# Query products further ahead, and a second unit of each head pair turned by DMA

### What does this kernel compute?

```python
latents = x @ W_down.T
keys = latents @ W_uk.T
values = latents @ W_uv.T
q = (x @ W_q.T).reshape(b, s, h, dh).transpose(0, 2, 1, 3)
k = keys.reshape(b, s, h, dh).transpose(0, 2, 1, 3)
v = values.reshape(b, s, h, dh).transpose(0, 2, 1, 3)
scores = jnp.einsum('bhqd,bhkd->bhqk', q, k) / jnp.sqrt(jnp.float32(dh))
scores = jnp.where(causal, scores, -jnp.inf)
attn = jax.nn.softmax(scores, axis=-1)
ctx = jnp.einsum('bhqk,bhkd->bhqd', attn, v)
return ctx.transpose(0, 2, 1, 3).reshape(b, s, h * dh) @ W_o.T
```

### What does the change do?

Query products run two pairs ahead for both token halves: the first half at steps 4, 5 and 6, the second at 9, 10 and 1. ScalarE's take of the second half is at step 2 instead of 4, the split of the first at step 7 instead of 9. Unit 6 of each pair (the seventh) goes the way of unit 1: GpSimd splits it, a DMA turns it, its context is done at step 8. Both use the same `far` buffers in turn. The DMA queue's order changes to match, and four of the six products of pair 1's second half are done ahead of step 0. In the last pair VectorE's last split comes ahead of its normalising.

```diff
--- before.py
+++ after.py
@@ -63,16 +63,18 @@
                   [(1, 2, 0), (1, 0, 3 * P)], [(1, 3, 0)]]
     HU = len(HEAD_UNITS)
     UNITS = 2 * HU
-    AFAR = 1
+    AFAR = (1, 6)
+    FARS = len(AFAR)
     CONTEXTS = {j: [j] for j in range(UNITS + 1)}
-    CONTEXTS[AFAR], CONTEXTS[AFAR + 2] = [], [AFAR, AFAR + 2]
-    TAKEN_AT = {4: (0, 0), 5: (0, 1), 8: (1, 0), 10: (1, 1)}
-    TURNED = UNITS - 1
-    ENDS = [AFAR, 4, 7, 9]
+    for u in AFAR:
+        CONTEXTS[u], CONTEXTS[u + 2] = [], [u, u + 2]
+    TAKEN_AT = {4: (0, 0), 5: (0, 1), 9: (1, 0), 10: (1, 1)}
+    TURNED = UNITS - FARS
+    ENDS = [1, 4, 6, 9]
     TURN = 3
     QUERY_BANK = 7
-    QUERY_PIECES = {6: (2, 0, 0, 2), 7: (2, 0, 2, 4), 8: (2, 0, 4, 6),
-                    1: (1, 1, 0, 2), 2: (1, 1, 2, 4), 3: (1, 1, 4, 6)}
+    QUERY_PIECES = {4: (2, 0, 0, 2), 5: (2, 0, 2, 4), 6: (2, 0, 4, 6),
+                    9: (2, 1, 0, 2), 10: (2, 1, 2, 4), 1: (1, 1, 4, 6)}
 
     Y_BANK = [0, 1, 2, 3, 4, 6, 0, 1]
     XT_BANK = [[6, 7], [4, 7]]
@@ -309,7 +311,7 @@
 
         def turned(j):
 
-            return sum(k % UNITS != AFAR for k in range(j + 1))
+            return sum(k % UNITS not in AFAR for k in range(j + 1))
 
         def score_bank(r, j):
 
@@ -345,21 +347,34 @@
                     sp.dma_start_transpose(cT[:, i, part, first:until, :],
                                            c[:, i, first:until, :].rearrange("p n c -> p (n c)")).then_inc(done, 16)
 
+            def move_queries(i, t):
+                for part, ready in enumerate((u_hi, u_lo)):
+                    sp.wait_ge(ready, i * 2 + (t + 1))
+                    for side in range(2):
+                        sp.dma_start(uc[LAT * part:LAT * (part + 1), i * 2 + side:i * 2 + side + 1, tokens(t)],
+                                     stage[LAT * side:LAT * (side + 1), part:part + 1, tokens(t)]).then_inc(u_moved[t], 16)
+
+            def turn_far(i, n):
+                sp.wait_ge(far_hi, i * FARS + n + 1)
+                sp.wait_ge(far_lo, i * FARS + n + 1)
+                if n == 1:
+                    sp.wait_ge(ctx_ps, 2 * B * i + 1)
+                elif i > 0:
+                    sp.wait_ge(ctx_ps, 2 * B * (i - 1) + 3)
+                sp.dma_start_transpose(far_pT, far_parts).then_inc(far_turned, 16)
+
+            move_queries(0, 0)
             for i in range(NP):
-                for t in range(2):
-                    for part, ready in enumerate((u_hi, u_lo)):
-                        sp.wait_ge(ready, i * 2 + (t + 1))
-                        for side in range(2):
-                            sp.dma_start(uc[LAT * part:LAT * (part + 1), i * 2 + side:i * 2 + side + 1, tokens(t)],
-                                         stage[LAT * side:LAT * (side + 1), part:part + 1, tokens(t)]).then_inc(u_moved[t], 16)
+                move_queries(i, 1)
+                if i >= 1:
+                    turn_far(i - 1, 1)
                 if i >= 2:
                     sp.wait_ge(clo_ready, B + 2 * B * (i - 1))
                     transpose_context(i - 2, 0, NB, cT_early)
-                sp.wait_ge(far_hi, i + 1)
-                sp.wait_ge(far_lo, i + 1)
-                if i > 0:
-                    sp.wait_ge(ctx_ps, 2 * B * (i - 1) + 1)
-                sp.dma_start_transpose(far_pT, far_parts).then_inc(far_turned, 16)
+                if i + 1 < NP:
+                    move_queries(i + 1, 0)
+                turn_far(i, 0)
+            turn_far(NP - 1, 1)
             sp.wait_ge(clo_ready, B + 2 * B * (NP - 1))
             transpose_context(NP - 2, 0, NB, cT_mid)
             for b in range(B):
@@ -485,20 +500,23 @@
                 pool.wait_ge(u_hi, i * 2 + 2)
                 nc.gpsimd.tensor_tensor(stage[:, 1, tokens(1)], u_raw[:, :], stage[:, 0, tokens(1)], ALU.subtract).then_inc(u_lo, 1)
 
-            def split_far(i):
-                pool.wait_ge(prob_ready, i * UNITS + AFAR + 1)
-                if i > 0:
-                    pool.wait_ge(far_turned, 16 * i)
+            def split_far(i, n):
+                at = i * FARS + n
+                pool.wait_ge(prob_ready, i * UNITS + AFAR[n] + 1)
+                if at > 0:
+                    pool.wait_ge(far_turned, 16 * at)
                 nc.gpsimd.tensor_copy(far_parts[:, 0:SEQ], far_prob).then_inc(far_hi, 1)
-                pool.wait_ge(far_hi, i + 1)
+                pool.wait_ge(far_hi, at + 1)
                 nc.gpsimd.tensor_tensor(far_parts[:, SEQ:2 * SEQ], far_prob, far_parts[:, 0:SEQ], ALU.subtract).then_inc(far_lo, 1)
 
-            split_far(0)
+            split_far(0, 0)
             for i in range(NP - 1):
                 split_second_queries(i + 1)
+                split_far(i, 1)
                 divide_context(i, 0)
-                split_far(i + 1)
+                split_far(i + 1, 0)
                 divide_context(i, 1)
+            split_far(NP - 1, 1)
             divide_context(NP - 1, 0)
             ffn(1)
 
@@ -631,11 +649,11 @@
 
                 u = j % UNITS
                 act.wait_ge(max_ready, i * UNITS + (j + 1))
-                if u == AFAR and j != u:
-                    act.wait_ge(far_lo, i + 1)
+                if u in AFAR and not (isinstance(i, int) and i == 0 and j == AFAR[0]):
+                    act.wait_ge(far_lo, i * FARS + j // UNITS * FARS + AFAR.index(u))
                 for n, (b, q, at) in enumerate(HEAD_UNITS[u % HU]):
                     cols = slice(at, at + P * (q + 1))
-                    last = nc.scalar.activation(far_prob[:, cols] if u == AFAR else prob[:, u % 2, cols], score_bank(r, j)[:, cols], ACT.Exp,
+                    last = nc.scalar.activation(far_prob[:, cols] if u in AFAR else prob[:, u % 2, cols], score_bank(r, j)[:, cols], ACT.Exp,
                                                 bias=nmax[:, u, n:n + 1], scale=-1.0)
                 last.then_inc(prob_ready, 1)
 
@@ -646,11 +664,11 @@
             def attention_step(i, r, j):
                 if not beyond(i, j + 3):
                     exponent(i, r, j + 3)
-                if j == 9 and not beyond(i + 2, 0):
+                if j == 7 and not beyond(i + 2, 0):
                     split_queries(i + 2, 0)
-                if j == 4 and not beyond(i + 1, 0):
+                if j == 2 and not beyond(i + 1, 0):
                     take_queries(i + 1)
-                if not beyond(i, j + 2) and (j + 2) % UNITS != AFAR:
+                if not beyond(i, j + 2) and (j + 2) % UNITS not in AFAR:
                     split(i, j + 2)
 
             def split_latents(t):
@@ -928,11 +946,11 @@
             def attention_step(i, j):
                 if j in TAKEN_AT:
                     take_context(i, *TAKEN_AT[j])
-                if not beyond(i, j + 1) and (j + 1) % UNITS != AFAR:
+                if not beyond(i, j + 1) and (j + 1) % UNITS not in AFAR:
                     split(i, j + 1)
                 if not beyond(i, j + 4):
                     row_max(i, j + 4)
-                if j == 9 and not beyond(i + 2, 0):
+                if j == 7 and not beyond(i + 2, 0):
                     split_queries(i + 2, 0)
                 if j in TAKEN_AT and TAKEN_AT[j][1] == B - 1:
                     invert_sums(i, TAKEN_AT[j][0])
@@ -981,8 +999,8 @@
                 dve.wait_ge(attn_ps, n + 1)
                 nc.vector.tensor_tensor(X[:, n, :], X[:, n, :], bank[OUT_BANK[n]][:, 0:D], ALU.add).then_inc(x_added[1], 1)
 
+            split(NP - 1, UNITS - 1)
             normalise_last(0)
-            split(NP - 1, UNITS - 1)
             split_last_context(0)
             normalise_last(1)
             split_last_context(1)
@@ -1234,7 +1252,7 @@
                 if first == 0 and t == 0:
                     pe.wait_ge(u_taken, i + 1)
                 if first == 0 and t == 1:
-                    pe.wait_ge(u_lo, i * 2 + 3)
+                    pe.wait_ge(u_lo, (i + 2) * 2 + 1)
                 queries(i + ahead, t, first, until)
 
             def scores(i, r, j):
@@ -1265,15 +1283,15 @@
                 unit = j % HU
                 if unit == 0 or unit == 2:
                     pe.wait_ge(ctx_free, i * (2 * B) + (j // HU * B + unit // 2 + 1))
-                if j == AFAR:
-                    pe.wait_ge(far_turned, i * 16 + 16)
+                if j in AFAR:
+                    pe.wait_ge(far_turned, i * (16 * FARS) + 16 * (AFAR.index(j) + 1))
                 else:
                     pe.wait_ge(pTlo_ready, i * TURNED + turned(j))
                 for b, q, at in HEAD_UNITS[unit]:
                     dst = bank[5 + b][:, q * (LAT + 1):(q + 1) * (LAT + 1)]
                     for k in range(q + 1):
                         n = SB * b + k
-                        if j == AFAR:
+                        if j in AFAR:
                             p_hi, p_lo = far_pT[:, at // P + k, :], far_pT[:, SB + at // P + k, :]
                         else:
                             p_hi, p_lo = (p[:, j % 2, at + P * k:at + P * (k + 1)] for p in (pT_hi, pT_lo))
@@ -1336,6 +1354,8 @@
```

(2 more changed lines are left out.)

### What did one profiled run look like?

How to read it: one execution, slowest core, us unless ns; L and a number is a source line. 1 busy time by engine, 2 the same in 40 slices (tenths; PEclk the granted TensorE clock), 3 DMA queues, 4 the chain that set the end, 5 groups by cost and what they waited for, 6 DMA issues and landing times.

```text
span 240.8 us, 6945 instructions
## 1 busy us (share of the span) xinstructions
PE 224.3 (93%) x2460; PEld 162.7 (68%) x2460; DVE 197.7 (82%) x591; ACT 155.7 (65%) x309; POOL 116.6 (48%) x179
## 2 busy tenths in 40 slices
PE   8799999999898997978989989989799999999995
PEld 2455469946586775756867857767667888865474
DVE  3988799987988997996998979989989637368793
ACT  2667873755787886895877868878778500344660
POOL 8342776692128565583594685655962400300320
PEclk9999999999999999999999999999999999999999
DMA  6999974011401417226145054161464140000005
GB/s 229 265 386 314 188 140 90 4 44 46 86 5 44 90 30 145 49 48 143 32 102 114 11 123 87 37 138 47 94 84 90 32 58 0 3 0 1 3 1 174
DMA packets 51587, 21.53 MB, mean 89 GB/s; under 512 B 42268, under 2 KB 51304, under 8 KB 51304
## 3 DMA queue, kind: packets, MB, share of 16 engines
q1 hardware_dynamic: 50360, 20.01, 36.2%
q10 hardware_dynamic: 1200, 1.18, 1.4%
HBM read 7.55 MB, written 1.05 MB: 36 GB/s over the span
## 4 chain that ended last, share of the span: by engine, by line
PE 52%; DVE 14%; POOL 9%; ACT 8%; DMA 8%; issue 5%; SPq 2%; ACTq 0%; POOLq 0%; DVEq 0%
PE bank L1062 12%; PE bank L1353 8%; PE bank L1261 7%; DMA wqo<-stage 6%; PE bank L1224 5%; ACT prob L638 3%; PE bank L1170 3%; PE bank L1252 3%; POOL stage L486 3%; PE bank L1253 3%; DVE pT_lo L903 3%; PE bank L1280 2%; ACT pT_hi L644 2%; SPq L353 2%; PE bank L1281 2%
## 5 line engine op out<-in xcount | busy, mean ns | idle before, releaser
L638 ACT ACTIVATE prob<-bank,nmax 128x384 f32<-128x384 f32 (+3 forms) x120 | 57.3, 522 | 12.8 <-DVE nmax L896 12.7
L896 DVE CUSTOM_DVE_ANT_0 bank<-bank,maskneg 128x384 f32<-128x384 f32 (+3 forms) x128 | 60.7, 506 | 2.4 <-PE bank L1253 2.1
L903 DVE TENSOR_TENSOR pT_lo<-bank,pT_hi 128x512 f16<-128x512 f32 x72 | 49.0, 681 | 8.9 <-ACT pT_hi L644 8.7
L644 ACT CAST pT_hi<-bank 128x512 f16<-128x512 f32 x72 | 42.6, 592 | 16.3 <-PE bank L1261 16.2
L1261 PE MATMUL bank<-ident,prob 128*128 128x128 f32 x288 | 45.4, 280 | 0.1
L1252 PE MATMUL bank<-latT_hi,wqo 128*128 128x384 bf16 (+3 forms) x128 | 37.3, 300 | 6.9 <-DMA wqo<-stage 6.9
L1280 PEld LDWEIGHTS bank<-lat,pT_hi 128*128 128x128 f16 x288 | 26.9, 96 | 14.1 <-DVE pT_lo L903 8.0
L1280 PE MATMUL bank<-lat,pT_hi 128*128 128x65 bf16 x288 | 34.0, 193 | 2.7 <-DVE pT_lo L903 2.2
L1281 PE MATMUL bank<-lat,pT_hi 128*128 128x64 bf16 x288 | 34.0, 195 | 0.0
L1253 PE MATMUL bank<-latT_lo,wqo 128*128 128x384 bf16 (+3 forms) x128 | 34.0, 299 | 0.0
L1282 PE MATMUL bank<-lat,pT_lo 128*128 128x65 bf16 x288 | 33.7, 192 | 0.0
(11 more groups left out here) (192 smaller groups left out, 502.6 us busy)
## 6 DMA issues: line engine op xcount, KB each, us to landing
wqo<-stage SPq DMA_DIRECT2D x64, 64.0 KB, 2.1
wqo<-in_L_attn_W_o_dram SPq DMA_DIRECT2D x2, 1024.0 KB, 6.6
wqo<-in_L_attn_W_q_dram SPq DMA_DIRECT2D x1, 2048.0 KB, 13.1
out_dram<-X SPq DMA_DIRECT2D x8, 128.0 KB, 1.8
X<-in_L_attn_x_dram ACTq DMA_DIRECT2D x1, 512.0 KB, 6.5
cT<-in_L_attn_W_uk_dram SPq DMA_DIRECT2D x1, 512.0 KB, 15.0
cT<-in_L_attn_W_uv_dram SPq DMA_DIRECT2D x1, 512.0 KB, 10.0
cT<-in_L_ffn_w_dram SPq DMA_DIRECT2D x1, 384.0 KB, 4.7
```

What stands on the lines that cost most here:

```text
L638: last = nc.scalar.activation(far_prob[:, cols] if u == AFAR else prob[:, u % 2, cols], score_bank(r, j)[:, cols], ACT.Exp, bias=nmax[:, u ...
L644: nc.scalar.copy(pT_hi[:, j % 2, :], bank[3 + j % 2][:, :]).then_inc(pThi_ready, 1)
L896: last = nc.vector.tensor_tensor_reduce(out=src[:, at:at + P * (q + 1)], in0=src[:, at:at + P * (q + 1)], in1=maskneg[:, SEQ - P * (q + 1) ...
L903: nc.vector.tensor_tensor(pT_lo[:, j % 2, :], bank[3 + j % 2][:, :], pT_hi[:, j % 2, :], ALU.subtract).then_inc(pTlo_ready, 1)
```

### How long did it take before?

| | |
|---|---|
| median of 3 runs | 242.63 us (242.59 to 242.88) |
| profiled execution | 242.53 us, its span 240.8 us |
| TensorE (PE) busy | 224.3 us, 93% |
| VectorE (DVE) busy | 197.7 us, 82% |
| ScalarE (ACT) busy | 155.7 us, 65% |
| GpSimd (POOL) busy | 116.6 us, 48% |
| ScalarE's high part of a turned unit, L644 | 72 times, mean 592 ns |
| VectorE's low part of a turned unit, L903 | 72 times, mean 681 ns |
| chain that ended last | PE 52%, DVE 14%, POOL 9%, ACT 8%, DMA 8%, issue 5% |
| granted clock | full in all slices |

### What was expected?

It took handovers between TensorE (14.3 us a pair) and VectorE (13.9) to hold a pair near 14.95 us: 7.4 us gained, perhaps 0.3 at the tail, about 0.5 lost at the start, giving 235.4 us, range 232.6 to 239.2.

### What happened to the run time?

The edit hardly moved the run time (+0.44%).

The changed kernel takes 243.96 us, median of 20 runs (242.34 to 246.46), against 242.77 us for the kernel before in 20 runs beside it: ratio 1.0044, 95% interval 1.0025 to 1.0063. It became slower by 0.4%; 235.4 us and a faster kernel were forecast. One run of the changed kernel, of 246.46 us, lay over 1.5% above its fastest and is left out of the ratio. The profiled execution took 244.1 us, its span is 242.3 us.

The account below looks back on a forecast made before the run.

Parts of the forecast that it names:

- the start: Before attention step 0: the query products now done ahead of it were forecast to cost about 0.5 us.
- The wait for the moved queries: In TensorE's scores: 6.9 us in 7 waits from 60 to 180 us, longest 1.8 us, expected to go.
- what the pair falls to: Attention stage: a pair of heads falls from 16.0 us to near 14.95, 7 x 1.05 = 7.4 us gained.
- the tight place: GpSimd ends near 138.0, turning lands near 141.1, step 8's context needs it between 141.1 and 141.5; small stall possible.
- The tail: At the kernel's end: the reordering was forecast to gain perhaps 0.3 us.
- the ceiling of what could be gained: TensorE's wait for moved queries plus transposes taken off it: 6.9 + 8 x 0.47 = 10.7 us.
- The way to the other side: Late GpSimd or queue, turning 4.3 us: TensorE waits about 2 us per pair at step 8, about 246.5 us; slower 0.07.

### Why was the prediction wrong?

The forecast was 235.4 us; the changed kernel takes 243.96 us against 242.77 us before.

**The main cause of the slower result is the start.** Four of the six products of pair 1's second query half were put ahead of attention step 0, and I had priced them at 0.5 us, their work. They need the bank in which queries are made, which VectorE frees only after the maxima of two more units and a low part. TensorE idled 2.96 us for it (60.8 to 63.7), with the scores and contexts that feed everybody queued behind. After that idle stretch the granted clock was 0.53 and then 0.62 for 2 us each, near the lower level of 1.2 GHz, where the kernel before has 1.00; two products took 1.06 us there, against 0.60 for the same two with the products moved behind step 0. The end of the first pair came 3.0 us later. With these products moved behind step 0 and nothing else changed, the kernel took 241.14 us, 2.8 us less, at a mean granted clock of 0.999 or more, and the end of the first pair came 0.1 us later than before. Three of the changed kernel's 20 runs had a mean clock of 0.999 or more and took 242.34 to 242.52 us, so I estimate that of the 2.8 us about 1.5 are the clock and the rest the wait. The Trainium skill, page "TensorE: Matmul & The Clock Gate", section "What's actually happening", names idleness as what puts the clock at 1.2 GHz; the trace agrees, with 0.53 of full clock behind 2.96 us of idle time.

**The wait for the moved queries went, as forecast.** It held 6.9 us of TensorE's time and is gone from the waits.

**The step that failed is what the pair falls to.** I took a pair as 16.0 us before, from one pair, and forecast 14.95 us, from busy times of 14.3 us for TensorE and 13.9 for VectorE and an allowance for their handovers that I hadn't worked out: 7.4 us gained. The mean of five pairs is 16.43 us before and 16.08 us after, and the pairs gave 2.1 us. The busy times were too low as well, since I divided by 7.5 pairs of 16.0 us: over five pairs of the changed kernel they are 14.7 and 14.3 us a pair. Two rings, closed rounds of engines that wait for one another, stand at about 15.9 us a pair, and neither shows in a busy share:

- VectorE and ScalarE: maximum (VectorE), exponent and high part (ScalarE), low part and next maximum (VectorE), one lap for two steps. With the queries' new schedule alone, unit 6 left on its old route and the early products behind step 0, a pair took 15.91 us (241.22 us in all). Of the chain that ended last, about two thirds were lines of these two engines from 112 to 130 us, a quarter was "issue" (time without a wait that the profile shows), and little was TensorE's. VectorE was busy 14.7 us of the pair and waited 1.0 us for ScalarE's high part. With half the columns of VectorE's low parts left out on top, and TensorE's work unchanged, a pair took 14.95 us and the kernel 233.7 us. That is the pair I had forecast, but it took a cut of 2.1 us a pair in VectorE's own work to reach it; that the number agrees is luck. So VectorE's steps held the pair and TensorE's work didn't; how much of it is the exchange with ScalarE, which wasn't shortened by itself, is read from the chain and the waits and not shown by a run.
- ScalarE, GpSimd, DMA, TensorE, VectorE: GpSimd divides the old context, splits the queries and unit 6, the DMA turns unit 6, step 8's contexts wait for it, VectorE takes them at steps 9 and 10, and GpSimd divides again. I had named the first part of this as the tight place, with about no slack, but treated it as a stall within a pair and not as a ring that sets the pair's length. With half of VectorE's low parts left out and unit 6 on the new route a pair took 15.42 us (236.61 us), with 29% of the chain from 90 to 170 us in the turning DMA; with GpSimd's work cut as well, 14.74 us (232.05 us). GpSimd's division cut alone, with VectorE's low parts whole, gave only 0.3 us (240.83 us).

One stretch of this second ring in the kernel after, from the chain of waits, start and length:

```profile
132.41 0.62 POOL cst L488
...
135.97 0.61 POOL stage L499
...
136.67 1.16 POOL stage L501
137.82 0.55 POOL xn L508
...
138.46 1.17 POOL xn L510
...
139.68 4.04 DMA xn<-xn
```

7.2 us of GpSimd, its short gaps within, and 4.0 us of DMA follow each other, with no more than 0.4 us between any two; I had the DMA at 3.1 us. Unit 6's turning of the pair before started at 123.80, so a lap is 15.9 us.

**The tail was mis-sized too.** I had a gain of 0.3 us from VectorE's last low part ahead of its normalising. From the last pair's first reciprocal to the end of the span it is 55.17 us before and 55.74 after; it is 55.73 with the queries' schedule alone and 55.66 with unit 6's route alone, and both have the new order. Read from the trace, VectorE waits 0.73 us for ScalarE's high part and the normalising stands behind it. The reordering was not measured by itself.

**The sum, step by step.** I had 7.4 us gained in the pairs, 0.3 in the tail and 0.5 lost at the start. In the profiled executions 2.1 us were gained in the pairs, 0.6 lost in the tail and 3.0 at the start: 1.5 us lost. Of the 8.7 us between the two sums 5.3 are the pairs, 2.5 the start and 0.9 the tail; with the pairs' gain so small, the start alone turned the result to slower.

**Unit 6's route was worth nothing that the runs can tell.** The change as a whole took 0.5 us a pair off TensorE's busy time and 0.6 each off VectorE's and ScalarE's, close to the 0.47, 0.68 and 0.59 forecast for this route. That would have shortened the first ring, but it brought the second one at about the same length: 241.14 us with it, 241.22 us without it, the early products behind step 0 in both. I had counted its 8 x 0.47 us into the ceiling of what could be gained. Without the earlier queries it is harmful: 271.32 us, a pair at 20.4 us, a part of it at a lower clock (mean 0.97).

**The way to the other side was half seen.** I gave "slower" 0.07, for a late turning of unit 6 alone. The turning does end late: TensorE waited for it once in each pair, up to 2.0 us. With the early products behind step 0, five pairs took 80.30 us with unit 6's route and 79.54 without, nearly all of the difference in one pair of 16.8 us whose turning took 4.8 us. What made the kernel slower was the start, which I had as a small cost.

**TensorE's busy time misled.** With the queries' schedule alone it was busy 15.6 of 16 us, and no line of it shown there held more than 2.5% of the chain from 84 to 176 us; half of VectorE's low parts left out made the kernel 7.5 us faster. The Trainium skill, page "Perfetto Trace Analysis", section "Identifying the Most-Contended Engine", says that matmul busy time is no good measure of how near TensorE is to its limit, as matmuls are pipelined; this trace agrees, with those 15.6 us beside a pair that fell by 1 us with TensorE's work unchanged.

### What carries over to other kernels?

Removing the wait that ends last gives back only what lies between it and the next bound, so before a forecast look for rings: follow one unit's work around the engines in their program order and add up one lap, with the idle time at each handover, because two engines that wait for each other in turns can look 92% and 80% busy, as VectorE and ScalarE did here, and TensorE, which waits for both, 98%. Give any product that is pulled ahead of a start the time at which its bank is free, not its own duration, since everything behind it in that engine's order waits too, and an idle TensorE may come back at a lower clock. Take the length of a repeated stage from several repeats.

### What did the runs show that was not expected?

- Idle time of 2.96 us in an otherwise busy stretch was followed by 4 us at 0.53 and 0.62 of the clock in the profiled run, and 17 of the 20 runs had a mean clock of 0.993 or lower. In the seven runs with the products moved it was 0.999 or more.
- The DMA that turns a unit took 3.0 to 4.8 us from issue to landing in the changed kernel (median 3.1), and the long ones lie on the chain: 4.80, 4.05 and 4.04 us in three of five pairs between 90 and 170 us.
- A cut of GpSimd's division was worth 0.3 us while VectorE's and ScalarE's ring stood at 15.9 us. Together with a cut of the queries' low part it was worth 4.6 us once that ring was shorter; the division's cut alone wasn't measured there.
